# Projected keys in DRAM: rows of 1664 columns, and blocks that begin on multiples of 256 bytes

## The diff under test

The rows of `dram_k_parts` grow from 1602 to `KPAD` = 13 x 128 = 1664 columns (6408 to 6656 bytes), and the blocks become 448, 384, 384 and 386 columns wide in place of 402, 400, 400 and 400. So each row of a block begins on a multiple of 256 bytes in DRAM; before, rows lay 6408 bytes apart and the blocks began 1608, 3208 and 4808 bytes into them. `attend` reads the first 1602 columns of each row.

```diff
@@ -138,7 +138,7 @@
 
 
     HALF = FEATS // 2
-    KC = [(0, 402), (402, 400), (802, 400), (1202, KCOLS - 1202)]
+    KC = [(0, 448), (448, 384), (832, 384), (1216, KCOLS - 1216)]
     MB = HALF // P
     HALVES = [("k", wk, 0), ("k", wk, 1), ("v", wv, 0), ("v", wv, 1), ("q", wq, 0), ("q", wq, 1)]
 
@@ -673,11 +673,11 @@
             def load(h):
                 par, f = h % HEAD_RING, h * DH
                 feats = slice(f, f + DH)
-                sp.dma_start(key_b[par][0:DH, 0:KCOLS].bitcast(F32), k_parts[0, feats, :]).then_inc(kc_loaded[par], 16)
+                sp.dma_start(key_b[par][0:DH, 0:KCOLS].bitcast(F32), k_parts[0, feats, 0:KCOLS]).then_inc(kc_loaded[par], 16)
                 sp.dma_start(query_c[par][0:DH, :].bitcast(F32), q_parts[0, feats, :]).then_inc(kc_loaded[par], 16)
                 for half in range(2):
                     rows = slice(half * DH, (half + 1) * DH)
-                    sp.dma_start(key_a[par][rows, 0:KCOLS].bitcast(F32), k_parts[half, feats, :]
+                    sp.dma_start(key_a[par][rows, 0:KCOLS].bitcast(F32), k_parts[half, feats, 0:KCOLS]
                                  ).then_inc(kq_loaded[par], 16)
                     sp.dma_start(query_a[par][rows, :].bitcast(F32), q_parts[0, feats, :]).then_inc(kq_loaded[par], 16)
                 sp.dma_start(query_b[par][0:DH, :].bitcast(F32), q_parts[1, feats, :]).then_inc(kq_loaded[par], 16)
@@ -1486,7 +1486,7 @@
         return nc.dram_tensor(name, shape, F32, kind="Internal").ap()
 
     q_parts = scratch("dram_q_parts", (2, FEATS, SEQ))
-    k_parts = scratch("dram_k_parts", (2, FEATS, KCOLS))
+    k_parts = scratch("dram_k_parts", (2, FEATS, KPAD))
     v_parts = scratch("dram_v_parts", (2, KT, P, FEATS))
     with ExitStack() as ctx:
         m = Memory(nc, ctx, "kept")
```

## What the kernel has to compute

```python
x = x + xattn(layernorm(x), ctx_1024, ctx_1024, mask, Wq, bq, Wk, bk, Wv, bv, Wo, bo)  # 16 heads of 64
x = x + ffn(layernorm(x), w_gate, w_up, w_down)        # fp4 grid, blocks of 16 along the last axis
# xattn: q = x @ Wq + bq; k = ctx @ Wk + bk; v = ctx @ Wv + bv
#        softmax(mask(q k^T / 8)) v @ Wo + bo
# x (4, 1024, 512), ctx_1024 (4, 1601, 512), float32; per core 512 rows of x, all 1601 keys
```

## The kernel as it stood

| what | before |
|---|---|
| median of 3 runs | 742.0 us (741.9 to 743.09) |
| the profiled execution | 744.1 us, span 742.3 us on the slowest core (730.6 to 742.3) |
| busy: TensorE, VectorE, ScalarE, GpSimd | 653.8, 583.3, 346.6, 358.2 us |
| DMA | 97.63 MB in 63413 packets, mean 132 GB/s |

### One profiled run, no edit

One profiled execution on the slowest core, in us unless ns is written; L12 is line 12 of the kernel. 1 busy time (PEld: TensorE's weight loads), 2 busy tenths in 40 slices (PEclk: granted clock), 3 DMA queues, 4 the chain that ended last, 5 costly groups with the idle time before them and its releaser, 6 DMA issues. The chain is left out here.

```text
span 742.3 us, 9707 instructions; the slowest of 8 cores (730.6 to 742.3 us)
## 1 busy us (share of the span) xinstructions
PE 653.8 (88%) x3212; PEld 536.0 (72%) x3212; DVE 583.3 (79%) x997; ACT 346.6 (47%) x632; POOL 358.2 (48%) x319
## 2 busy tenths in 40 slices
PE   5889789988945899999999999999998866799997
PEld 5888677766832577777777777777776645699996
DVE  2489799999867788898888888888854488977665
ACT  3332023223320577777777777777784321222221
POOL 1026656544361444544444445555552552776652
PEclk9999899998975899999999999999998987899999
DMA  8869987786559966655655555666032000000001
GB/s 230 230 185 218 253 221 219 276 257 242 217 201 218 199 142 141 139 120 120 129 129 129 122 130 123 137 141 142 2 114 71 1 0 1 0 1 1 1 2 58
DMA packets 63413, 97.63 MB, mean 132 GB/s; under 512 B 6017, under 2 KB 43010, under 8 KB 63362
## 3 DMA queue, kind: packets, MB, share of 16 engines
q1 hardware_dynamic: 61138, 88.34, 47.2%
q0 software_dynamic: 2224, 8.65, 4.3%
HBM read 64.92 MB, written 32.00 MB: 131 GB/s over the span
## 5 line engine op out<-in xcount | busy, mean ns | idle before, releaser
L827 ACT ACTIVATE att_p_hi<-att_s_bank 128x512 fp32r<-128x512 f32 x208 | 124.7, 600 | 104.2 <-PE att_s_bank L735 101.4
L860 DVE TENSOR_TENSOR att_p_lo<-att_s_bank,att_p_hi 128x512 fp32r<-128x512 f32 x208 | 140.8, 677 | 13.5 <-ACT att_s_bank L829 12.0
L665 POOL TENSOR_TENSOR att_acc<-att_acc,att_p_hi 128x512 f32<-128x512 f32 x96 | 123.2, 1283 | 41.5 <-ACT att_p_hi L827 37.0
L869 DVE TENSOR_REDUCE att_pmax<-att_c_bank 128x1 f32<-128x512 f32 x192 | 129.2, 677 | 13.3 <-PE att_c_bank L776 11.8
L829 ACT ACTIVATE att_s_bank<-att_s_bank 128x512 f32<-128x512 f32 x208 | 124.8, 600 | 0.0
L776 PE MATMUL att_c_bank<-att_key_b,att_query_c 128*128 128x512 f32 x192 | 81.6, 432 | 19.0 <-DMA att_query_c<-dram_q_parts 11.5
L734 PE MATMUL att_s_bank<-att_query_a,att_key_a 128*128 128x512 f32 x208 | 86.4, 415 | 7.3 <-DMA att_query_b<-att_nmax_rows 7.2
L303 POOL TENSOR_TENSOR proj_a<-proj_a,proj_magic 128x1024 f32<-128x1024 f32 (+1 forms) x19 | 39.9, 2100 | 109.2 <-DVE proj_magic L473 109.2
L661 POOL TENSOR_TENSOR att_acc<-att_p_hi 128x512 f32<-128x512 f32 x16 | 20.6, 1289 | 131.5 <-issue 104.4
L735 PE MATMUL att_s_bank<-att_query_b,att_key_b 128*128 128x512 f32 x208 | 82.6, 397 | 0.0
L755 PE MATMUL att_l_bank<-att_p_lo,att_val 128*66 128x512 f32 x208 | 82.0, 394 | 0.0
(11 more groups left out here) (216 smaller groups left out, 1548.0 us busy)
## 6 DMA issues: line engine op xcount, KB each, us to landing
dram_v_parts<-proj_stage SPq DMA_DIRECT2D x26, 512.0 KB, 3.8
att_val<-dram_v_parts SPq DMA_DIRECT2D x16, 832.0 KB, 8.8
att_key_a<-dram_k_parts SPq DMA_DIRECT2D x32, 400.5 KB, 7.2
dram_k_parts<-proj_stage SPq DMA_DIRECT2D x24, 400.0 KB, 6.4
att_key_b<-dram_k_parts SPq DMA_DIRECT2D x16, 400.5 KB, 4.8
proj_a<-in_w_gate_up POOLq DMA_DIRECT2D x11, 512.0 KB, 7.1
dram_q_parts<-proj_stage SPq DMA_DIRECT2D x8, 512.0 KB, 2.8
att_query_a<-dram_q_parts SPq DMA_DIRECT2D x32, 128.0 KB, 7.2
```

The costliest lines, as they stand in the source:

```text
L665: nc.gpsimd.tensor_tensor(acc[h % 2][:], acc[h % 2][:], p_hi[e % HI_RING][:].bitcast(F32), ALU.add).then_inc(summed, 1)
L827: nc.scalar.activation(p_hi[e % HI_RING][:], s_bank[e % S_RING][:], ACT.Exp, scale=DH ** -0.5).then_inc(hi_made, 1)
L860: nc.vector.tensor_tensor(p_lo[e % LO_RING][:], s_bank[e % S_RING][:], p_hi[e % HI_RING][:].bitcast(F32), ALU.subtract).then_inc(lo_made, 1)
L869: nc.vector.tensor_reduce(pmax[h % 2][:, qt, c:c + 1], bank[:], AX.X, ALU.max).then_inc(c_freed, 1)
```

## Expected

VectorE's 6.2 us of idle time from 55 us on was taken to bound the key stage's gain. The sum was 742.0 - 4.0 (idle time back) + 0.5 (wider first block) = 738.5 us, between 733 and 743.

## Measured

Run time went down by 0.51%.

The changed kernel took 738.15 us (737.31 to 739.71, 5 runs) beside 742.0 us (741.9 to 743.09) for the kernel before on the same chip: a ratio of 0.9949, 95% interval 0.9932 to 0.9965. The predicted time was 738.5 us.

A forecast was written before the change was run, and what follows sets the result against it.

The forecast's parts named there:

- Stores are dear because of where rows begin: Key stage, 20 to 118 us: stores of 1600-byte rows beginning anywhere take 6.4 us; beginning on 256 bytes, 4 to 5 us.
- ScalarE's 58.1 us of waiting for stores, and through it TensorE's 11.7 us of waiting for VectorE: Key stage: slow stores hold staging buffers, so ScalarE waits 58.1 us and TensorE 11.7 us, not all of which returns.
- VectorE's idle time, 6.2 us from 55 to 118 us, bounds the gain, and 4 us of it come back: Key stage from 55 us: it can't shrink by more than VectorE's 6.2 us idle; 4 us counted as gain.
- The wider first block costs 0.5 us: First key block, 402 to 448 columns: its four loads, 8.5 us each, grow by a tenth, costing 0.5 us.
- The loads of padded rows into attention change nothing: Later loads of padded key rows into attention: cost put at nothing.
- The rival, many short rows on crowded DMA engines: Key stores: dear through many short rows on crowded DMA engines, so nothing returns; 743.5 us, with 0.15 for slower.

## Review

### Why the prediction held, and the step of it that missed

The main cause: a store of 384 or 386 key columns whose rows begin on a multiple of 32 bytes lands in about 3.5 us, and stores with few or no such rows take about two to three times as long. ScalarE then gets its staging buffer late, and VectorE, which is busy nearly all the time here, stands idle for ScalarE. With the changed kernel's rows moved by 8 bytes and nothing else, the stores of 384 columns went from 3.4 to 9.7 us and the time to 1.0109 of that of before; moved by 32 or 64 bytes they landed in 3.8 us, with ratios of 0.9924 and 0.9919. The change itself gave 0.9949.

From 20 us to the issue of the last key store VectorE does the same work in both kernels, 79.8 to 80.4 us on every core; what the change took away is idle time, 13.0 us of it before and 9.0 after on the median core. Of what is left, 7.7 to 9.8 us by core are waits for the context to be loaded and split. The slowest core before and after (busy us of matmuls, weight loads, VectorE, ScalarE and GpSimd, then granted clock, DMA share and GB/s):

```profile
20.00:117.90 97.90, 83.77 (x392) 77.27 (x391) 80.39 (x97) 26.67 (x38) 43.90 (x23) 0.91 0.88 226
```

```profile
20.00:111.20 91.20, 79.47 (x401) 72.62 (x402) 80.11 (x98) 27.80 (x40) 43.82 (x23) 0.96 0.72 243
```

The mean granted clock of TensorE rose too, from 0.91 to 0.96 of full speed, but it doesn't set the pace here: in the kernel before with six staging buffers in place of four, one core had 0.90 in this stretch and still issued its last key store at 108.9 us, the first of its eight cores to do so.

- **Stores are dear because of where rows begin.** Right, and the size was too small: forecast 4 to 5 us in place of 6.4, measured 3.5 us for 24 of the 32 stores. The eight of 448 columns still take 7.0 us (402 columns before: 11.4). Their rows aren't slow: transfers of that length took 74 ns in the median and at most 78 in nine of ten, over all cores. These stores go out among large loads of inputs and weights, and most likely wait behind them, which no run shows by itself. The multiple of 256 bytes that the change provides is more than is needed.
- **ScalarE's 58.1 us of waiting for stores, and through it TensorE's 11.7 us of waiting for VectorE, were read as the cost of the stores, of which a part would come back.** This step missed. After the change both are mostly still there, 48.5 and 9.7 us, and with two more staging buffers beside rows on multiples of 32 bytes ScalarE's fell to 31 to 43 us by core (44 to 50 without) with no further gain that could be measured. TensorE's longest wait is 4.7 us before and 4.9 after, and it comes from something else. VectorE and then TensorE on the slowest core of the changed kernel, in order of time (start, us, engine; idle before it and releaser in brackets):

```profile
71.71 4.12 DVE L421 TENSOR_TENSOR proj_w_lo<-proj_wraw,proj_w_hi 128x2048 fp32r<-128x2048 f32 x1
75.76 1.21 DVE L458 TENSOR_REDUCE proj_peak<-proj_a 128x64 f32<-128x1024 f32 x1
77.00 1.09 DVE L460 TENSOR_SCALAR kept_gu_scale<-proj_peak 128x64 f32<-128x64 f32 x1
78.13 0.55 DVE L462 RECIPROCAL proj_inv<-kept_gu_scale 128x64 f32<-128x64 f32 x1
78.60 0.58 DVE L491 SCALAR_TENSOR_TENSOR proj_stage<-proj_obank,proj_bk,proj_stage 128x448 fp32r<-128x448 f32 x1
```

```profile
79.24 0.69 PE L345 MATMUL proj_obank<-proj_ctx_hi,proj_w_hi 128*128 128x384 f32 x1 [4.88 <-DVE proj_stage L491]
```

  VectorE splits the next weights for 4.1 us and quantises for 3 us before it comes to the output whose bank TensorE needs. No store has a part in that. What the slow stores did cost was VectorE's own wait for ScalarE: 0.7 to 6.7 us by core before, at most 0.4 after, and 10.6 to 16.9 us with the rows moved by 8 bytes. On seven cores VectorE also waited 0.4 to 1.2 us for ScalarE's half of the weights' split before, and on none after.
- **VectorE's idle time, 6.2 us from 55 to 118 us, bounds the gain, and 4 us of it come back.** This term carried the sum and held. On the slowest core 5.0 us came back (6.2 became 1.2), the median core issued its last key store 4.3 us earlier, and the kernel gained 3.85 us. That the sum came within 0.4 us is partly luck: no row gave the 4 out of 6.2 us, and on two other chips kernels with the same blocks and pitch, shifted by 32 and 64 bytes, gained 5.7 and 6.0 us. That VectorE is the limit was shown by two more staging buffers, which won 0.7% in the kernel before and added nothing that could be measured to one whose rows begin on multiples of 32 bytes (0.9916 with them, 0.9924 without).
- **The wider first block costs 0.5 us.** About right as far as can be told: the median core's ScalarE reached the first output at 21.1 us in place of 20.7. The new blocks with the old pitch ran at 1.0004 of the time of before (0.9979 to 1.0029), an interval too wide to show half a microsecond.
- **The loads of padded rows into attention change nothing.** Right: those of `att_key_a` land in 7.2 us before and after, on the slowest core of each.
- **The rival, many short rows on crowded DMA engines.** Refuted: the rows moved by 8 bytes are as many and as long, and landed in 9.7 us. Crowding isn't what cost most of the lost time either: with six staging buffers in the kernel before, the DMA engines were busy throughout from 55 to 105 us on core 0, the stores took 8.2 us, and the kernel was 0.7% faster. A small part may be crowding: there VectorE waited 0.4 to 2.8 us for loads of weights.

The Trainium skill, on its page "Collectives: The Full Stack", section "Rules for kernel authors", asks for buffers of collectives on multiples of 32 bytes, since this prevents a read-modify-write in hardware. The rows of plain stores behaved in line with that figure, with 3.8 us when begun 32 bytes past a multiple of 256 and 9.7 us when begun 8 bytes past it; starts on 16 bytes weren't tried, and a read-modify-write itself is shown by no run here.

The Trainium skill, on its page "DMA: Bandwidth & Descriptors", section "How a descriptor splits into AXI transactions", says that a transfer that doesn't begin on 256 bytes starts at the boundary below, and that the bytes before its start are fetched unused and still cost beats of 32 bytes. That is said of reading. Carried over to the writing of a row of 1536 bytes, it would make 48 beats on the boundary, 49 beats if begun 8 or 32 bytes past it and 50 beats if begun 64 bytes past it, an estimate from that page. The stores took 3.4 us on the boundary and 9.7, 3.8 and 3.8 us at 8, 32 and 64 bytes past it, so what is stated for reading doesn't carry over to these stores. The loads of keys, with rows of 6408 bytes, agree with so small a price: 6.9 us when begun 8 bytes off, 7.0 in the kernel before.

### What to carry to other kernels

When a store to DRAM lands slowly for its size, look at where each of its rows begins before looking at how many there are: here a start on a multiple of 32 bytes was enough, which row pitch and block offsets both have to keep, and the new blocks without the new pitch won nothing. Then ask which engine's idle time the slow store makes, as only that comes back: here most of ScalarE's 50 us of waiting were slack, and the few us in which VectorE, busy nearly all the time, waited for ScalarE were the cost. Where the layout can't be changed, more staging buffers can buy most of the same few us, as two did here; the two gains didn't add.

### What was not expected of the hardware

- A store is very sensitive to where its rows begin and little, if at all, to where they end: rows of 386 columns begin on a multiple of 256 bytes and end 8 bytes past a multiple of 32, and landed in 3.5 us as those of 384 columns did.
- Loads of the same rows weren't sensitive: begun 8 bytes off, the loads of `att_key_a` took 6.9 us on core 0 (7.0 before).
- The price is in the DMA engines' own time: with the shift by 8 bytes the queue took 88.1% of their time for 17.51 MB from 20 to 122 us on core 0, and 60.0% for 20.96 MB in the changed kernel, 1.8 times as much per MB. Yet not every row pays: over all cores, single transfers of rows of 386 columns took 66 ns in the median and at most 68 in nine of ten in the changed kernel; begun 8 bytes further on, a quarter of them still took no more than 66 ns, the median was 116, and one in ten took 292 or longer.
- A layout in which one row in four begins on a multiple of 32 bytes (the kernel before) was better than one with a round pitch in which none does: 1.1% in time.
